# Twenty multiplications of the unit matrix in TensorE's waits ahead of the experts, in a decoder layer on eight cores

## What was changed

After the last `product` of the second linear PE issues 16 matmuls (`keep_clock(16)`), and after the transposes of `zn` four more (`keep_clock(4, 2)`). Each multiplies the 128x128 bf16 unit matrix with itself, repeated to 512 columns, into a bank that nobody reads (5, and for the four 2, which `gate_up(0)` starts anew). To have bank 5 free, the banks of the linears are placed anew: the third and fourth spread of `sm` share bank 2, so DVE waits for both before it takes the third; the fourth turned tile of weights lies in bank 3, where the first spread of `sr` was, so PE waits for `xsi` ahead of it; the turned tiles of x and the products move by one bank, and x tile `t` waits for `t` cleared tiles of the same linear.

```diff
-        SM_BANK, SR_BANK, WSC_BANK = (0, 1, 2, 5), (3, 4, 6, 6), 7
-        TURN_BANK = {"w": (0, 1, 2, 5), "x": (3, 4, 0, 1)}
-        QM_BANK = (6, 7, 2, 5)
+        SM_BANK, SR_BANK, WSC_BANK, IDLE_BANK = (0, 1, 2, 2), (3, 4, 6, 6), 7, 5
+        TURN_BANK = {"w": (0, 1, 2, 3), "x": (4, 0, 1, 2)}
+        QM_BANK = (6, 7, 3, 4)
...
-                    dve.wait_ge(sbp, 2 * KD * lin + k + 1)
+                    dve.wait_ge(sbp, 2 * KD * lin + (KD if k >= 2 else k + 1))
...
-                    ins = nc.vector.tensor_tensor(wn[:, :, c], wn[:, :, c], ps[:, SM_BANK[k], 0:P].unsqueeze(1
+                    ins = nc.vector.tensor_tensor(wn[:, :, c], wn[:, :, c], ps[:, SM_BANK[k], k // 3 * P:(k // 3 + 1) * P].unsqueeze(1
...
+            def keep_clock(n, bank=IDLE_BANK):
+
+                for _ in range(n):
+                    nc.tensor.matmul(ps[:, bank, :], identb[:], identb[:].unsqueeze(1).to_broadcast([P, TT, P]),
+                                     start=True, stop=True)
...
-                    over(ps[:, SM_BANK[k], 0:P], sm, k).then_inc(sbp, 1)
+                    over(ps[:, SM_BANK[k], k // 3 * P:(k // 3 + 1) * P], sm, k).then_inc(sbp, 1)
...
-                    if t >= 2 and what == "x":
-                        pe.wait_ge(qc, t - 1)
+                    if what == "w" and t == 3:
+                        pe.wait_ge(xsi, lin + 1)
+                    if t and what == "x":
+                        pe.wait_ge(qc, PARTS * lin + t)
...
+                if lin:
+                    keep_clock(16)
...
                 ins.then_inc(t3, 1)
+            keep_clock(4, 2)
```

## The computation

```python
def _smooth_quant_linear(x, w):                 # x: [T, D], w: [O, D]
    amax_x, amax_w = max|x| over rows, max|w| over rows
    s = sqrt(max(amax_x, EPS) / max(amax_w, EPS)); s = max(s, EPS)
    xs, ws = x / s, w * s
    x_scale, w_scale = max|xs|, max|ws| along the last axis, each max(., EPS) / 127
    x_q, w_q = clip(round(xs / x_scale)), clip(round(ws / w_scale))
    return x_q @ w_q.T * x_scale * w_scale.T

x = x + mamba2_mixer(layernorm(x))              # in_proj, conv, 64 heads, out_proj
h = _smooth_quant_linear(layernorm(x), fside)   # first quantized linear: 512 x 512
a = silu(gate) * up                             # the two halves of h
x = x + _smooth_quant_linear(a, ctx)            # second quantized linear: 256 inputs
z = layernorm(x)
w = top_p_weights(softmax(z @ router_w.T), 0.9)
for e in range(8):                              # dense experts, weights in float32
    x = x + ((silu(z @ gate_w[e].T) * (z @ up_w[e].T)) @ down_w[e].T) * w[:, e:e + 1]
```

## Baseline

| | |
|---|---|
| time, median of 3 runs | 490.69 us (490.47 to 491.67) |
| the profiled execution | 491.01 us, span of its slowest core 489.5 us |
| spans of the 8 cores | 482.6 to 489.5 us |
| busy over the span | PE 88%, DVE 69%, ACT 50%, POOL 18% |
| chain that ended last | PE 67%, DVE 12%, issue 8%, ACT 6% |

### Its profile

How to read it: one execution, slowest core, us unless ns; L and a number is a source line. 1 busy time by engine, 2 the same in 40 slices (tenths; PEclk the granted TensorE clock), 3 DMA queues, 4 the chain that set the end, 5 groups by cost and what they waited for, 6 DMA issues and landing times.

```text
span 489.5 us, 9421 instructions; the slowest of 8 cores (482.6 to 489.5 us)
## 1 busy us (share of the span) xinstructions
PE 430.5 (88%) x3278; PEld 301.9 (62%) x3278; DVE 336.9 (69%) x512; ACT 242.5 (50%) x325; POOL 90.5 (18%) x100
## 2 busy tenths in 40 slices
PE   0698699999999935762999999999999999999997
PEld 0566466666564524331886785867858768587683
DVE  2678978889887879786377586583874838838131
ACT  1579555666543425652465554463553636636020
POOL 5355635445521003013500000000000000000000
PEclk9899999999999965755899999999999999999999
DMA  4976668353377912010677468365583674843001
GB/s 112 282 239 147 121 151 187 84 173 103 96 164 235 311 67 86 1 44 15 201 257 236 153 210 262 139 229 195 167 259 140 221 248 132 259 133 124 2 0 44
DMA packets 59775, 76.23 MB, mean 156 GB/s; under 512 B 6544, under 2 KB 43920, under 8 KB 59344
## 3 DMA queue, kind: packets, MB, share of 16 engines
q1 hardware_dynamic: 58576, 75.51, 51.7%
q10 hardware_dynamic: 1152, 0.12, 0.2%
HBM read 70.50 MB, written 0.92 MB: 146 GB/s over the span
## 4 chain that ended last, share of the span: by engine, by line
PE 67%; DVE 12%; issue 8%; ACT 6%; POOL 3%; DMA 2%; SPq 1%; DVEq 1%; POOLq 0%; ACTq 0%
PE ps L1310 19%; PE ps L1312 19%; PE ps L1311 19%; PE ps L1466 3%; DMA spread_c<-in_upT 2%; PE ps L1545 1%; SPq L484 1%; PE ps L1450 1%; PE ps L1453 1%; POOL xs L562 1%; DVE win L944 1%; DVE wsc L1140 1%; ACT decays L727 1%; DVE cacc L890 1%; PE ps L1503 1%
## 5 line engine op out<-in xcount | busy, mean ns | idle before, releaser
L1310 PE MATMUL ps<-bT,win 128*128 128x256 bf16 x256 | 70.8, 276 | 1.7 <-DVE cT L1238 1.7
L1311 PE MATMUL ps<-cT,win 128*128 128x256 bf16 x256 | 70.7, 276 | 0.0
L1312 PE MATMUL ps<-bT,win 128*128 128x256 bf16 x256 | 70.7, 276 | 0.0
L1312 PE MATMUL ps<-bT,workb 128*128 128x256 bf16 x256 | 69.8, 273 | 0.0
L1310 PE MATMUL ps<-bT,worka 128*128 128x256 bf16 x256 | 69.8, 273 | 0.0
L1311 PE MATMUL ps<-cT,worka 128*128 128x256 bf16 x256 | 69.8, 273 | 0.0
L1290 DVE TENSOR_TENSOR gs<-cacc,ps 128x512 f32<-128x512 f32 x32 | 21.8, 682 | 58.5 <-ACT cacc L825 58.3
L825 ACT ACTIVATE cacc<-ps 128x512 f32<-128x512 f32 x32 | 18.8, 588 | 65.4 <-PE ps L1312 65.4
L817 ACT ACTIVATE xn<-gs 128x512 bf16<-128x512 f32 x32 | 20.1, 630 | 59.0 <-DVE gs L1290 56.7
L1293 DVE TENSOR_TENSOR spread_c<-gs,xn 128x512 bf16<-128x512 f32 x32 | 22.1, 692 | 27.0 <-ACT xn L817 27.0
L1273 DVE TENSOR_TENSOR workb<-room,worka 128x1024 bf16<-128x1024 f32 x32 | 37.4, 1221 | 2.8 <-ACT worka L647 2.8
(11 more groups left out here) (272 smaller groups left out, 965.4 us busy)
## 6 DMA issues: line engine op xcount, KB each, us to landing
room<-in_downT SPq DMA_DIRECT2D x32, 512.0 KB, 5.0
room<-in_gateT SPq DMA_DIRECT2D x30, 512.0 KB, 4.4
room<-in_upT SPq DMA_DIRECT2D x30, 512.0 KB, 4.6
room<-in_winT SPq DMA_DIRECT2D x4, 1024.0 KB, 14.7
spread_c<-cums SPq DMA_DIRECT2D x16, 256.0 KB, 5.4
room<-decays SPq DMA_DIRECT2D x64, 64.0 KB, 2.6
et<-spread SPq DMA_DIRECT2D x8, 448.0 KB
wst<-in_woutT SPq DMA_DIRECT2D x8, 256.0 KB, 7.1
```

Source lines behind the costliest of these rows:

```text
L1310: nc.tensor.matmul(dst, wh, mh, start=first, stop=False)
L1311: nc.tensor.matmul(dst, wh, ml, start=False, stop=False)
L1312: return nc.tensor.matmul(dst, wl, mh, start=False, stop=last)
```

## On the chip

The edit hardly moved the run time (-0.41%).

| | before | after |
|---|---|---|
| time, median of all runs | 491.03 us | 489.57 us |
| ratio after to before | | 0.9959 (0.9950 to 0.9969), -2.0 us (-2.5 to -1.5) |
| span of the slowest core, profiled | 489.5 us | 487.6 us |
| spans of the 8 cores, profiled | 482.6 to 489.5 us | 481.4 to 487.6 us |

The account below looks back on a forecast made before the run. PE's matmuls bound the kernel from 231.70 us, a chain of short DVE, ACT and PE steps before. -2.1 - 0.5 + 0.2 = -2.4, with some weight on the second case -2.3: 488.4 us, between 487.3 and 490.1.

Parts of the forecast that it names:

- Experts at full clock, -2.1 us: From the first expert matmul: if the clock survives until the transposes, 4.16 us of work at half speed become 2.08, -2.1 us.
- What holds the clock: Idle time ahead of the transposes: sixteen products raise the clock, which may or may not survive from their end until 228.02.
- possible delay: Ahead of the first expert: the last four products, 1.7 us at the lower level, plus bank waits delay it by 0.5 us.
- second case: Clock lost before the transposes: PE works nearly without a gap from 228.02, clock rises near 232.2, still about -1.8 us.
- Transposes, -0.5 us: Transposes ahead of the experts: if the clock survives, they lose about half of one tile's 0.97 us, -0.5 us.
- Rise of the clock: Second linear's end: PE working without a gap from 219.00 raises the clock after some 4.2 us, near 223.2.
- Banks, +0.2 us: DVE's third multiplication, due near 184.16, waits for the fourth spread, done at 184.09 plus the signal: +0.2 us.
- New banks and waits: Rival tested after the forecast: the new banks and waits themselves shorten the kernel, ratio near 0.996; no chance given.
- Instructions in PE's waits, whatever their work: Rival tested after the forecast: having instructions at hand in PE's waits is enough, ratio 0.996; no chance given.

## Looking back

### Why the prediction was right, and where its steps were not

The forecast was 488.4 us, 2.3 us less than before, from the first expert matmuls at full clock (-2.1), faster transposes (-0.5) and the price of the new banks (+0.2). The change took the time to 0.9959 of before (0.9950 to 0.9969), -2.0 us. "The sixteen" are below the unit products behind the second linear, "the four" those behind the transposes of `zn`.

**The main cause.** The change gains because PE is at work without a long gap from the transposes into the experts, so its clock stands at 2.4 GHz, or gets there sooner, when the stretch begins that PE's matmuls bound. From the first expert matmul to the end the median core took 257.79 us before and 255.78 after. The length of this stretch follows the clock on every core: before, the clock rose 2.7 to 6.0 us after the first expert matmul, and the stretch less half of that time is 255.6 to 255.8 us on each of the eight; less half of the time at the lower level, it is 255.6 to 256.0 us on all 64 cores of the eight profiles, before, after and of the experiments. The four products behind the transposes carry this: with the four alone it is 255.80 us (ratio 0.9955, 0.9935 to 0.9975), with the sixteen alone 257.50 (0.9990, 0.9969 to 1.0011). That the sixteen shorten the kernel at all beside the four isn't shown: the change as a whole measured 0.9959 and, once more beside the experiments, 0.9960 (0.9944 to 0.9976), no better than the four alone.

**Experts at full clock, -2.1 us: right in size.** Before, on its slowest core, the first 4.16 us of expert matmuls ran at half the clock; half of that is 2.1, and the measured -2.0 is the difference of the medians. This core lies near the middle of the eight, 2.7 to 6.0 us; another would have given 1.4 to 3.0 us.

**What holds the clock: the step that failed.** The prediction let the sixteen do the work: if the clock survived until the transposes, the experts would start at full clock, and the last four were named only as a possible delay, 1.7 us of work that with the bank waits holds the first expert up by 0.5 us. With the sixteen alone the transposes took 1.08 us in place of 1.94 on five cores, so the clock did last until then. But it was lost on every core before it could serve the experts for more than 0.4 us: on four while the transposes ran, behind 3.0 to 3.4 us in which PE idled, and on four about when the experts began, behind another 1.9 us of idleness. The forecast came out because the four are in the change too. Its second case, that PE working from the first transpose on would raise the clock near 232.2 and still give 1.8 us, rests on the four, though it doesn't say so, and is in effect the kernel with the four alone: there the clock rose at 232.18 on the slowest core, and the experts gained 2.0 us.

**Transposes, -0.5 us: under-sized.** The stretch from the first transpose to the first expert matmul went from 3.68 to 2.97 us, -0.7, on the cores whose clock was up. The forecast took half of one tile's transposes as the saving, and that was right: ScalarE's copy of the first tile starts 1.18 us after the first transpose before and 0.72 after, -0.46. It put nothing on ScalarE's wait for the second tile, 0.26 us before, which is gone.

**Rise of the clock: one moment in the forecast, many in the trace.** I had put it 4.2 us after the second linear's products began; on the slowest core after it came 3.1 us after them (219.18 to 222.28), on the eight cores 2.2 to 5.4 us, and with the four alone 2.7 to 4.5 us after the first transpose. The moment isn't a fixed delay from a core's own work. The Trainium skill, "TensorE: Matmul & The Clock Gate", Part 1, says the same of it: the window in which the activity is watched is free-running and doesn't start anew with the kernel, so the transition varies. The eight traces agree, in that one program raised the clock at so different moments of its work.

**Banks, +0.2 us: over-sized.** They cost 0.09 us in the first linear, DVE's wait for the fourth spread, the same on every core. With the banks and waits alone, without the products, the ratio was 1.0003 (0.9979 to 1.0027).

**Why the slowest core gains 2.0 and not 2.6 us.** The medians of the stretches add up to -0.71 - 2.01 + 0.09 = -2.6. But the two slowest cores of the profiled run, 487.6 and 487.5 us, are the two that lost the clock in between: one took 256.43 us for the experts, the other 3.64 us ahead of them. Against the medians of before that is -0.71 - 1.36 + 0.09 = -2.0 and -0.04 - 2.01 + 0.09 = -2.0. That the forecast of -2.3 lies near the time is luck in part: it foresaw no such loss, and it counted too little for the transposes (-0.5 for -0.71) and too much for the banks (+0.2 for +0.09).

What loses the clock again with the change is a long idle stretch between the sixteen and the transposes, and an early rise is what makes it long, since the sixteen then end sooner. On these two cores it rose 0.6 and 1.4 us after the first of the sixteen, which were then done in 3.9 and 4.3 us and left PE idle for 3.5 and 3.0 us ahead of the transposes. On the six others it rose 3.1 to 3.7 us after it, the sixteen took 5.1 to 5.4 us, and 1.9 to 2.2 us of idleness were left. In a second profile of the same kernel five cores rose early (0.6 to 1.3 us), idled 3.1 to 3.5 us and lost it, and three rose late (3.2 to 3.9 us), idled 1.8 to 2.2 us and kept it. With twenty-four products in place of sixteen five cores rose early too (0.8 to 1.7 us), but idled only 1.2 to 1.6 us, and no core lost it (2.97 us and 255.7 to 255.8 on all eight). The ratio, 0.9948 (0.9929 to 0.9966), is the -2.6 us that the stretches add up to, but it overlaps with that of the change.

The latest cores aren't always those that lose it: in the second profile one that did ended at 482.3 us, second of the eight. But all seven that lost it in the two profiles had taken 21.1 to 21.8 us between the two linears, from the scaled weights of the first to the maxima of the second, and the nine others 20.2 to 21.1, so they tend to be late already. Why the two go together stays open.

**The rivals.** New banks and waits: ruled out above. Instructions in PE's waits, whatever their work: with all twenty products cut to 16 columns the transposes took 3.68 us and the experts 257.46, ratio 0.9995 (0.9977 to 1.0012). Instructions alone don't do it; PE has to be kept at work. By the Trainium skill, "TensorE: Matmul & The Clock Gate", Part 1, "the default state is throttled, and activity releases the throttle"; the runs agree, 255.78 us for the experts with wide products and 257.46 with narrow ones.

### What to carry to other kernels

Where a chain of small steps leads into a stretch bound by TensorE, read the granted clock at that stretch's first matmul: the time until it rises, halved, is what can be won (4.16 us, so 2.1, on one core; 1.4 to 3.0 over the eight). Put the filler into the last gap ahead of that stretch first, since work that raises the clock earlier is worth only what the clock does in between: the four products in the last gap gave the 2.0 us of the experts, the sixteen ahead of them at most 0.7 more, which the time of the slowest core didn't show. Look at all the cores, since each one raises and loses the clock at its own moment, and the slowest sets the time.

### What the runs showed of the hardware

- The clock can fall while PE is working again: with the sixteen alone, on one core at 230.14 us, 0.36 us after the first expert matmul had started at full clock, and with the change on its slowest core at 229.12, 0.92 us after the transposes had begun.
- The clock was lost without one long idle stretch, too. With the sixteen alone, the order was idle 1.8 to 2.2 us, transposes of 1.1 us, idle 1.9, and four of four such cores lost it. With four more products behind the transposes, 2.0 us of work between idle stretches of 1.9 to 2.2 and 1.0 us, six of six such cores kept it.
- Products that PE puts into a bank nobody reads held nothing up ahead of the transposes: from the second linear's maxima to the first transpose all variants took 21.0 us, as before.
